# One kernel, four edits: the last context bank, the wait for row maxima, the order of first-chunk weights, and one down tile's order

## What was changed

PSUM becomes one tensor `K.PS` that all three blocks share, instead of tensors of each block, and five semaphores move with it. The last of the final unit's four banks (`a = 3`) is divided and split at the head of the tail's block, no longer at the end of attention's; Wo tile 13, the first that reads it, waits for it, as do the first transposes and the load of chunk 0. The turn of the row maxima stands after the fourth of six `weigh` calls and waits for the block that last used its bank. In the Wo stage the splits of chunk 0 are spread over tiles 5 and 6 in another order, and at tile 7 the splits of the transposed inputs stand behind the norm. In step 1 of gate and up, what evacuates the products stands between the splits of chunk 1. Down tile 4 begins with the chunks from 18 on and takes 0 to 17 after them.

```diff
@@ phase_attention, tensor @@
-                wait(pe, K.m_red, min(G, UNITS * BB))
+                wait(pe, K.m_red, G - M_RING + 1)
                 turn_rows(nc, K, M[G % M_RING])
...
-                for b in av:
+                for i, b in enumerate(av):
                     weigh(*b)
-                if maxed is not None:
-                    rows(maxed, min((g + MAX_LEAD) * QB + HB, UNITS * BB))
+                    if maxed is not None and i == HB:
+                        rows(maxed, min((g + MAX_LEAD) * QB + HB, UNITS * BB))
@@ phase_attention, scalar: rows(...) now stands before empty(u, a) @@
-                    if u == FINAL:
-                        last_high(a)
+                    if u == FINAL and a < 3:
+                        last_high(nc, act, K, a)
@@ phase_attention, vector @@
-                    if u == FINAL:
-                        last_context(a)
+                    if u == FINAL and a < 3:
+                        last_context(nc, dve, K, a)
+                        last_low(nc, dve, K, a)
@@ new functions, called by both blocks @@
+def last_context(nc, dve, K, a):
+    bank = K.AV[(FINAL * 4 + a) % 2]
+    dve.wait_ge(K.av_done, FINAL * BB + base(2 * a + 2))
+    wait(dve, K.l_cu, a)
+    inverse = K.work[:, RING * QW + 4 * T:RING * QW + 4 * T + 2 * P]
+    nc.vector.reciprocal(inverse, bank[:, 1, :, :].rearrange("p t n -> p (t n)")).then_inc(K.l_inv, 1)
+    dve.wait_ge(K.l_inv, a + 1)
+    here = K.cu[:, FINAL % 2, a * 2 * P:(a + 1) * 2 * P]
+    nc.vector.tensor_tensor(here, bank[:, 0, :, :].rearrange("p t n -> p (t n)"), inverse, ALU.mult).then_inc(K.l_cu, 1)
+def last_high(nc, act, K, a):
+    act.wait_ge(K.l_cu, a + 1)
+    nc.scalar.activation(context_of(K, FINAL, 0)[:, 2 * a:2 * a + 2, :],
+                         by_tile(K.cu[:, FINAL % 2, :])[:, 2 * a:2 * a + 2, :], ACT.Copy).then_inc(K.l_hi, 1)
+def last_low(nc, dve, K, a):
+    dve.wait_ge(K.l_hi, a + 1)
+    nc.vector.tensor_tensor(context_of(K, FINAL, 1)[:, 2 * a:2 * a + 2, :],
+                            by_tile(K.cu[:, FINAL % 2, :])[:, 2 * a:2 * a + 2, :],
+                            context_of(K, FINAL, 0)[:, 2 * a:2 * a + 2, :], ALU.subtract).then_inc(K.l_lo, 1)
@@ phase_tail, sync @@
+            sp.wait_ge(K.l_lo, 4)
             load_chunk(0)
@@ phase_tail, tensor @@
+                if i < 2:
+                    pe.wait_ge(K.l_cu, 4)      # in transposes(i)
...
+            ODD_ORDER = [*range(PLACES[1][3][0], CHUNKS), *range(PLACES[1][3][0])]
...
+                if tile_at(i) == UT + 6:
+                    pe.wait_ge(K.l_lo, 4)      # in the loop over Wo tiles
...
-            for i in range(4, NT - 1):
+            for c in ODD_ORDER:
+                down(4, c, (0, 1), ODD_ORDER)
+            for i in range(5, NT - 1):
@@ phase_tail, scalar @@
+            last_high(nc, act, K, 3)           # ahead of all else
...
-                if complete:
+                if complete and i != CHUNK0_DONE:          # CHUNK0_DONE = 7
                     x_high(i // 2 - 1, 0)
+                if i == CHUNK0_DONE - 1:
+                    high(0, 3)
                 spread(i)
                 normalise(i)
-                if complete:
+                if i == CHUNK0_DONE - 1:
+                    high(0, 4)
+                if i == CHUNK0_DONE:
+                    x_high(i // 2 - 1, 0)
+                elif complete:
                     x_high(i // 2 - 1, 1)
...
                 deviation(i)
-                if i in (5, 6):
-                    for j in ((0, 1), range(2, N_PROD))[i - 5]:
+                if i == CHUNK0_DONE:
+                    x_high(i // 2 - 1, 1)
+                if i in (CHUNK0_DONE - 2, CHUNK0_DONE - 1):
+                    for j in ((0, 1, 2), (5, 6))[i - CHUNK0_DONE + 2]:
                         high(0, j)
...
             gate2(0)
             gate1(0)
+            keep_m2(1)
+            high(1, 0)
             high1(0)
+            high(1, 1)
             high2(0)
+            keep_m1(1)
+            high(1, 2)
+            high(1, 3)
+            high(1, 4)
+            gate2(1)
+            high(1, 5)
+            gate1(1)
+            high(1, 6)
+            high1(1)
+            high2(1)
-            for e in range(1, N_E):
+            for e in range(2, N_E):
@@ phase_tail, vector @@
+            last_context(nc, dve, K, 3)
+            last_low(nc, dve, K, 3)            # both ahead of all else
...
+                wait(dve, t_ok, e)             # in part_u(e)
...
-                if i > 1 and i % 2 == 1:
+                if i > 1 and i % 2 == 1 and i != CHUNK0_DONE:
                     x_low(i // 2 - 1)
+                if i == CHUNK0_DONE - 1:
+                    low(0, 3)
...
+                if i == CHUNK0_DONE - 1:
+                    low(0, 4)                  # behind the residual add of tile 6
...
+                if i == CHUNK0_DONE:
+                    x_low(i // 2 - 1)          # behind the second norm of tile 7
...
                     low(0, 0)
                     low(0, 1)
+                    low(0, 2)
                 elif i == 6:
-                    for j in range(2, N_PROD):
-                        low(0, j)
+                    low(0, 5)
+                    low(0, 6)
...
             up2(0)
+            part_u(1)
             low1(0)
+            low(1, 0)
             low2(0)
+            low(1, 1)
+            low(1, 2)
+            part_w(1, 0)
+            low(1, 3)
+            part_w(1, 1)
+            low(1, 4)
+            part_w(1, 2)
+            low(1, 5)
+            gated1(1)
+            low(1, 6)
+            up2(1)
+            low1(1)
+            low2(1)
-            for e in range(1, N_E):
+            for e in range(2, N_E):
@@ phase_tail, gpsimd @@
             part_v(0)
+            combine(1, 0)
+            combine(1, 1)
             gated2(0)
...
-                if ahead and b == 1:
+                if ahead and b == 1 and e > 1:
                     combine(c + 1, 0)
                     combine(c + 1, 1)
@@ build @@
+        K.PS = ctx.enter_context(nc.psum_tensor("ps", [P, 8, TB], F32))
+        K.av_done, K.l_inv, K.l_cu, K.l_hi, K.l_lo = (ctx.enter_context(nc.semaphore(n))
+                                                      for n in ("av_done", "l_inv", "l_cu", "l_hi", "l_lo"))
...
-            K.AV = [heads.enter_context(nc.psum_tensor(f"av{i}", [P, 2, 2, P], F32)) for i in range(2)]
-            K.last_pair = [av[:].rearrange("p x t n -> p (x t n)") for av in K.AV]
+            K.last_pair = [K.PS[:, 6 + i, :] for i in range(2)]
+            K.AV = [bank.rearrange("p (x t n) -> p x t n", x=2, t=2) for bank in K.last_pair]
```

More of the change, by code:

```diff
@@ L242, in phase_project @@
         sb = lambda n, s, d: ctx.enter_context(nc.sbuf_tensor("a_" + n, s, d))
-        ps = lambda n, s, d: ctx.enter_context(nc.psum_tensor("a_" + n, s, d))
         sem = lambda n: ctx.enter_context(nc.semaphore("a_" + n))
@@ L268, in phase_project @@
         rs = sb("rs", [P, 2], F32)
-        XP = ps("xp", [P, NC, P], F32)
-        VP = [ps(f"vp{i}", [P, TB], F32) for i in range(2)]
-        PR = [[ps(f"pr{h}", [P, TB], F32) for h in range(2)], K.last_pair]
+        XP = K.PS[:, 0:2, :].rearrange("p b n -> p (b n)").rearrange("p (c q) -> p c q", c=NC)
+        VP = [K.PS[:, 2 + i, :] for i in range(2)]
+        PR = [[K.PS[:, 4 + h, :] for h in range(2)], K.last_pair]
         x_in = [sem(f"x_in{i}") for i in range(3)]
@@ L283, in phase_project @@
         p_mm, r_mul, r_out = K.p_mm, K.r_mul, K.r_out
-        MB = [XP[:, 4 * i:4 * i + 4, :].rearrange("p c q -> p (c q)") for i in range(2)] + [VP[1][:]]
+        MB = [XP[:, 4 * i:4 * i + 4, :].rearrange("p c q -> p (c q)") for i in range(2)] + [VP[1]]
         xv = x.rearrange("(n p) e -> n p e", p=P)
@@ L436, in low @@
                 dve.wait_ge(hi_ok, n + 1)
-                nc.vector.tensor_tensor(K.xT[:, 1, :, n * P:(n + 1) * P], XP[:], K.xT[:, 0, :, n * P:(n + 1) * P],
+                nc.vector.tensor_tensor(K.xT[:, 1, :, n * P:(n + 1) * P], XP, K.xT[:, 0, :, n * P:(n + 1) * P],
                                         ALU.subtract).then_inc(lo_ok, 1)
@@ L575, in high @@
                 act.wait_ge(tr_ok, n + 1)
-                nc.scalar.activation(K.xT[:, 0, :, n * P:(n + 1) * P], XP[:], ACT.Copy).then_inc(hi_ok, 1)
+                nc.scalar.activation(K.xT[:, 0, :, n * P:(n + 1) * P], XP, ACT.Copy).then_inc(hi_ok, 1)
             def weight_high(g):
@@ L622, in _ @@
             act.wait_ge(K.rows_t, 1)
-            copy_rows(nc, K, VP[0][:])
+            copy_rows(nc, K, VP[0])
             act.wait_ge(rstd_ok, NT)
@@ L691, in project @@
                             pe.wait_ge(sc_ok, N_GROUPS + 1)
-                            turn_rows(nc, K, VP[0][:])
+                            turn_rows(nc, K, VP[0])
                         for a, b in ((0, 0), (0, 1), (1, 0)):
@@ L727, in _, with context_of, by_tile @@
                         values(n)
+FINAL = UNITS - 1
+def context_of(K, u, half):
```

(46 more changed lines are left out.)

## The program it belongs to

```python
# x: (2, 1024, 1024); 32 query heads, 8 key/value heads, 32 columns a head
def attn(x):                      # q, k rotated (RoPE); causal softmax(q k^T / sqrt(32)) v
    ...
    return ctx @ Wo.T
def ffn(x):                       # Wg, Wu, Wd: 4-bit values in int32, (w - zero) * scale for each group of 64
    h = silu(x @ Wg.T) * (x @ Wu.T)        # 2752 columns
    return h @ Wd.T
x = x + layernorm(attn(layernorm(x)))
x = x + layernorm(ffn(layernorm(x)))
```

## The kernel as it stood

| what | value |
| --- | --- |
| median of three runs | 2333.04 us |
| the profiled execution's own time | 2332.4 us |
| its span in the profile | 2330.7 us |
| TensorE matmul busy | 2266.7 us (97%) |
| VectorE busy | 1360.0 us (58%) |
| ScalarE busy | 848.6 us (36%) |
| GpSimd busy | 629.2 us (27%) |
| mean granted TensorE clock | 0.993 |

### Its profile

One profiled execution on the slowest core, in us unless ns is written; L12 is line 12 of the kernel. 1 busy time (PEld: TensorE's weight loads), 2 busy tenths in 40 slices (PEclk: granted clock), 3 DMA queues, 4 the chain that ended last, 5 costly groups with the idle time before them and its releaser, 6 DMA issues. The chain is left out here.

```text
span 2330.7 us, 48181 instructions
## 1 busy us (share of the span) xinstructions
PE 2266.7 (97%) x20405; PEld 1245.2 (53%) x20405; DVE 1360.0 (58%) x2080; ACT 848.6 (36%) x1371; POOL 629.2 (27%) x486
## 2 busy tenths in 40 slices
PE   6999999999999999999999999999999999999998
PEld 4555567777777764444444444444444444444443
DVE  7654676676776634778666666666666687000101
ACT  3211056777777672334332323323233322000000
POOL 1533222222222221332433323333333200100010
PEclk9999999999999999999999999999999999999999
DMA  4424032212111103223232232332322497514111
GB/s 172 150 98 104 30 117 56 47 39 56 38 49 47 39 22 100 73 91 102 61 91 75 62 82 58 88 80 56 82 64 68 124 247 203 195 37 136 36 37 37
DMA packets 119128, 195.01 MB, mean 84 GB/s; under 512 B 16256, under 2 KB 83584, under 8 KB 115840
## 3 DMA queue, kind: packets, MB, share of 16 engines
q1 hardware_dynamic: 118912, 191.91, 29.0%
HBM read 141.30 MB, written 50.05 MB: 82 GB/s over the span
## 5 line engine op out<-in xcount | busy, mean ns | idle before, releaser
L168 DVE TENSOR_REDUCE mpart<-b_m 128x4 f32<-128x512 f32 x528 | 327.9, 685 | 161.3 <-PE b_m L155 161.3
L1355 PE MATMUL d_ps<-region,d_wc 128*128 128x512 f16 x1848 | 403.0, 380 | 8.0 <-ACT wos L1491 5.4
L1355 PE MATMUL d_ps<-region,held 128*128 128x512 f16 (+1 forms) x1848 | 382.6, 379 | 0.0
L885 ACT ACTIVATE region<-b_st,k_score 128x512 f32<-128x512 f32 x576 | 349.3, 696 | 88.8 <-PE b_st L827 88.1
L1355 PEld LDWEIGHTS d_ps<-region,d_wc 128*128 128x128 f16 x1848 | 181.1, 98 | 227.7 <-issue 11.8
L1355 PEld LDWEIGHTS d_ps<-region,held 128*128 128x128 f16 (+1 forms) x1848 | 173.8, 99 | 207.0 <-issue 0.4
L848 PE MATMUL av<-region,held 128*32 128x128 f32 x4608 | 233.7, 275 | 0.0
L848 PE MATMUL av<-region,ones 128*32 128x128 f32 x4608 | 231.4, 273 | 0.0
L1739 DVE BATCH_NORM_STATS2 d_o_st<-d_ps 128x6 f32<-128x512 f32 x32 | 20.8, 690 | 312.4 <-PE d_ps L1390 312.4
L991 POOL TENSOR_SCALAR_AFFINE_SELECT region<-region 128x512 f32<-128x512 f32 x128 | 80.4, 635 | 401.9 <-ACT region L885 401.9
L1382 PE MATMUL d_ps<-region,wos 128*128 128x512 f16 x816 | 181.9, 383 | 3.8 <-DMA held<-h_rows 3.8
(11 more groups left out here) (227 smaller groups left out, 3120.3 us busy)
## 6 DMA issues: line engine op xcount, KB each, us to landing
early<-q_rows SPq DMA_DIRECT2D x48, 256.0 KB, 4.2
h_rows<-d_xin SPq DMA_DIRECT2D x42, 256.0 KB, 2.6
h_rows<-d_x SPq DMA_DIRECT2D x42, 256.0 KB, 3.0
wos<-in_gu_sz SPq DMA_DIRECT2D x40, 256.0 KB, 6.8
d_zn<-in_gu_sz SPq DMA_DIRECT2D x40, 256.0 KB, 6.8
early<-in_x SPq DMA_DIRECT2D x16, 512.0 KB, 5.7
q_rows<-wos SPq DMA_DIRECT2D x64, 128.0 KB
d_xin<-in_x SPq DMA_DIRECT2D x16, 512.0 KB, 3.9
```

Of the source, the lines that this page charges most:

```text
L168: nc.vector.tensor_reduce(K.mpart[:, :, l, s - base(l)], bank.rearrange("p (h c) -> p h c", h=GQ), AX.X, ALU.max)\
L885: nc.scalar.activation(p32[:, G % RING, :], ST[G % ST_RING][:], ACT.Exp, scale=K.k_score[:, place_of(u)[1] // 2:place_of(u)[1] // 2 + 1]). ...
L1355: last = nc.tensor.matmul(bank(e, j)[p:p + w, :], wc[c % 2][:, j, a, k, 0:w], K.X[:, 4 * b:4 * b + 4, FACTOR[j], x, k, :], start=(j in OPE ...
```

## Expected

The prediction took TensorE, busy 97% of the span, to bound the kernel. Five terms of 5, 4.5, 7, 7 and 6.5 us sum to 30 us, cut to 28 for small waits elsewhere: 2305 us, range 2299 to 2313.

## On the chip

The edit saved 1.0% of the run time.

| | kernel before | changed kernel |
| --- | --- | --- |
| median | 2333.36 us (4 runs) | 2309.56 us (4 runs) |
| lowest and highest | 2330.95, 2334.55 | 2308.4, 2311.85 |
| profiled execution, span | 2332.4, 2330.7 us | 2310.37, 2308.6 us |
| mean granted TensorE clock | 0.993 | 0.996 |

The changed kernel is faster: ratio 0.9898, 95% interval 0.9886 to 0.9911, or 23.8 us by the medians. The forecast was 2305 us with a range of 2299 to 2313.

The account below looks back on a forecast made before the run.

Parts of the forecast that it names:

- The turn of the row maxima: Attention: the 0.34 us wait in each of 13 units, 4.4 us in all, goes with some time behind it; 5 us.
- The join ahead of the Wo stage: Before the Wo stage: VectorE's divide and split leave the path of 3.51 us idle and 95 slow matmuls; gain 4.5 us.
- The Wo stage: Wo tile 9: the 5.46 us wait for tile 7's norm goes, with 24 slow matmuls behind it; 7 us.
- Step 1 of gate and up: Gate and up: the 5.39 us wait for one product's copy goes, with 48 slow matmuls; 7 us.
- Down tile 4: Down product: chunks 18 to 21 first cover the 3.8 us wait for h's last piece; slow matmuls go too; 6.5 us.
- The path to the other side: Attention: maxima not ready at the earlier turn, TensorE waits 2 us more in 15 units, 2335 us; chance of slower 0.03.

## Looking back

### Why the prediction came out as it did

The main cause of the gain is that waits went at five separate places where TensorE, which is busy 97% of the span, had stood idle. Undone or done alone, the parts are worth, by medians: the last context bank at the join 2.9 us, the turn of the row maxima 3.6 us, the order of chunk 0's splits in the Wo stage 3.2 us, the order in step 1 of gate and up 6.3 us, and the chunk order of down tile 4 6.1 us. That is 22.1 us of the 23.8 us measured, or 19.8 us where each is counted from the kernel before as it ran beside it. Each of these figures can be off by a microsecond or more, as runs of the kernel before lie up to 7.2 us apart, so the remaining 2 to 4 us is not evidence of anything else. In the profiled pair TensorE's idle time fell by about 17.5 us and its busy time by about 4.6 us. This counts as busy the 5.3 us of gaps that 94 missing matmul records leave in the changed kernel's trace. The forecast was 2305 us from a sum of 30 us cut to 28; 2309.56 us was measured. In the profiled pair the span fell by 22.1 us, 7.9 us less than the sum: the join and the Wo stage fell short by 3.8 us, the projection stage took 3.4 us more, which no term held, and 0.5 us is the turn.

- The turn of the row maxima was to give 5 us: 4.4 us of recorded wait plus a little behind it. With the turn put back alone, attention took 571.3 us in place of 566.6, and the kernel 3.6 us more. The mechanism was right, and so was the size, within the runs' spread.
- The join ahead of the Wo stage was to give 4.5 us, 2.9 of it idle time and 1.6 a clock that falls behind it. The idle time went, from 3.51 to 0.35 us. With the bank put back alone the idle time was 3.51 us again and the kernel took 2.9 us more; the clock did not fall in that profiled run. The idle part was right. The clock part was there in the kernel before (95 matmuls at 235 ns each, 218 ns in the changed kernel) and missing in the run with the bank put back.
- The Wo stage is the term that was mis-sized. The norm that TensorE waited for at tile 9 was late, and with the weight splits spread out, "it should end before TensorE needs it: 7 us". With the old order put back alone the kernel took 3.2 us more. The wait of 5.46 us at tile 9 and its slow matmuls did go. Three waits ate the rest, 3.8 us together, where the sum allowed 2 us for all small waits. First, the new order puts a third subtract on VectorE ahead of tile 6's statistics. It ran beside a GpSimd add and took 1755 ns where its kind takes 685 ns, and TensorE's wait ahead of tile 8 grew from 0.87 to 2.54 us. With that one piece (its subtract, and its copy on ScalarE) moved behind the norm the wait was 0.87 us again. Second, a wait of 1.02 us for the norm came up ahead of tile 10, where there had been none. Third, TensorE reached the last transposes earlier, and its wait there for the normalised rows of tile 14 grew from 1.14 to 2.88 us; with the old order put back it was 1.8 us. The prediction looked at one tile's chain and did not follow the norms to the last tile. What holds those back is argued and not tested: the chain runs through VectorE, busy for 51.2 us of the last 67, and ScalarE.
- Step 1 of gate and up was to give 7 us. With it put back alone the kernel took 6.3 us more: the wait of 5.39 us, and 48 matmuls in 13.08 us where 10.4 is the steady time. Right in mechanism and size.
- Down tile 4 was to give 6.5 us. Done alone it gave 6.1 us: no wait, and no slow matmul behind it. Right in mechanism and size.
- The path to the other side, that the maxima are not ready at the earlier turn, did not come about. They were ready 0.75 us ahead in 13 of the 16 units and 0.10 us ahead in the last: in one unit of the changed kernel the second part is written at 478.88 to 479.07 us and the turn starts at 479.82 us.

The join, the Wo stage, step 1 and the down tile held about 8 us of clock in the sum of 30 us. In the trace of the kernel before the clock did fall to 1.2 GHz at all four places, and in that of the changed kernel at none of them, so this pair has that share. It is not the same in every trace. In the eight traces of this case, from the join on, the clock fell at each of the six waits of 5.4 to 5.5 us and at the one of 3.8 us, at two of three of 3.51 us, at neither of the two of 2.8 and 2.9 us, at three of four of 2.5 us, and at one of three of 2.4 us. The projection stage, whose order of work the change leaves alone, is where the clock went against the changed kernel in the profiled run: it ended 3.4 us later, with TensorE's busy time up from 287.0 to 290.2 us. Here is TensorE at the same place, first before, then after (timeline):

```profile
75.41 1.09 PE L657 MATMUL a_xp<-a_ident,early 128*128 128x128 f32 x8 [0.65 <-DVE early L432]
76.43 0.38 PE L647 MATMUL a_vp<-a_top,ones 1*128 1x1 f32 x2
76.74 10.53 PE L694 MATMUL av<-region 128*128 128x512 f16 x48
```

```profile
75.78 1.97 PE L656 MATMUL ps<-a_ident,early 128*128 128x128 f32 x8 [0.65 <-DVE early L431]
77.68 0.58 PE L646 MATMUL ps<-a_top,ones 1*128 1x1 f32 x2
78.19 12.49 PE L693 MATMUL ps<-region 128*128 128x512 f16 x48
```

The idle time ahead is the same 0.65 us (with 1.6 to 1.7 us a microsecond earlier), and the same 48 matmuls take 10.53 us in one and 12.49 us in the other. The stretch from 60 to 100 us had a mean granted clock of 1.00 before and 0.91 after, so that TensorE spent some 7 us of it at 1.2 GHz; over the six further kernels it was 1.00 three times and 0.96 three times. Whether the shared PSUM tensor has any part in the later end of the projection stage was not settled: the two traces with the old tensors end it at 308.0 and 310.0 us, the six with the new one at 309.7 to 311.4 us, and no kernel changed the tensors alone. The clock is not all of it: with the old turn put back the stretch had a clock of 1.00 and yet the stage ended 1.7 us later than before, as TensorE waited 1.86 us, until 88.35 us, for a norm on VectorE; in the kernel before there is no such wait. That 128x1024 norm took 1.4 and 1.7 us in the two traces with the old tensor and 2.1 to 2.7 us in the six with the new one, each time with GpSimd at work beside it. Whether the tensor or only the time at which the transfers land makes that difference was not tested.

On the slow subtract, the Trainium skill's page "SBUF — State Buffer", section "Who interferes with whom", says that a VectorE instruction with two inputs in SBUF contends with a GpSimd instruction that reads SBUF, and that the order of issue decides which of the two is held up. The trace agrees: the subtract reads two SBUF tensors, GpSimd's add ran from 965.45 to 967.03 us, the subtract started behind it at 965.83 us, and it ended about 0.55 us behind the add.

### What to carry to other kernels

Where one engine is busy nearly all of the span, list its idle spells one by one with what releases each; each wait that can be moved off it is worth about its length, and the parts add up (20 to 22 of 23.8 us here). Discount a wait in a stage where TensorE waits for other engines at many tiles: follow their chain through the whole stage, not only to the one tile (of 7 us expected there, 3.2 us were kept). Count the idle time as gain, and put the slow matmuls behind it down apart: here they stood behind all seven waits of 3.8 us and more from the join on, and behind six of the twelve of 2.4 to 3.5 us. Compare busy times of two traces only where the numbers of matmul records are the same.

### What the runs showed of the hardware

- The clock behind a wait is not fixed by the length of the wait. Behind the join's 3.51 us of idle time, 95 matmuls took 235 ns each and, in the changed kernel with the last bank put back in attention, 88 took 218 ns each. Behind an equal 0.65 us wait, with one of 1.6 to 1.7 us a microsecond earlier, the clock fell in one run and not in the other. The Trainium skill's page "TensorE: Matmul & The Clock Gate", section "What's actually happening", says that the gate judges how busy the array has been in periods that run free of the kernel's start; that fits an outcome that varies from trace to trace, though no run here tests it.
- A 128x512 subtract on VectorE that takes 685 ns alone took 1755 ns beside a GpSimd add of 1.58 us. In the same stage the 1.2 us residual add took 2.1 to 2.3 us at several tiles.
- A 128x32 instruction of VectorE in attention (the first of the two that write the row maxima) took 0.18 us in 2 of 16 units and 1.15 to 1.17 us in the other 14, in all eight traces. Those 14 each ran beside a GpSimd instruction (in the changed kernel an add that had started 1.2 us earlier) and ended 0.04 us behind its end; the other 2 had none beside them.
